# Experts stage: first weights as the stationary side, loaded per tile; second weights resident

### What does this kernel compute?

```python
logits = xt @ Wr + br                                   # 2048 x 8
gate = jnp.max(jax.nn.softmax(logits, axis=-1), axis=-1)
idx = jnp.argmax(probs, axis=-1)                        # one expert for each row
h1 = jnp.maximum(xt @ W1[idx] + b1[idx], 0.0)           # W1[e]: 256 x 1024
y = (h1 @ W2[idx] + b2[idx]) * gate                     # W2[e]: 1024 x 256
x = layernorm(x + y)
```

### What was edited?

The 8 experts' second weights are now the ones kept in SBUF, loaded during the cross-attention. The first weights are loaded tile by tile, 1 MB each, by the expert's number, into one of four buffers. The hidden layer takes a 128 x 128 block of the first weights as the stationary side and the transposed x as the moving side, so that its result comes out transposed, in the two banks that held the transposes of h. The copies of h and its transposes are gone. TensorE, ScalarE and SyncE have their tiles unrolled. `ps_h` is renamed `ps_c` and holds only the counts of the routing. VectorE's part of the stage (`y_out`, `relus`, `total`, `normed` and their order) is otherwise unchanged, and so is GpSimd's.

```diff
...
+W1_BUFS = 4
...
             for e in range(NE):
-                sp.dma_start(expert_w1[:, e, :, :], a["ffn_W1"][e, :, :].rearrange("(k p) f -> p k f", p=P)).then_inc(w1_loaded, 16)
+                sp.dma_start(expert_w2[:, e, :, :], a["ffn_W2"][e, :, :].rearrange("(f p) d -> p f d", p=P)).then_inc(w2_loaded, 16)
...
-        w2 = sb("w2", [P, NE, FT, D])
+        w1 = [sb(f"w1_{i}", [P, KD, F]) for i in range(W1_BUFS)]
...
-        h = sb("h", [P, F])
...
-        ps_h = [ps(f"h_ps{i}", [P, 512]) for i in range(2)]
+        ps_c = [ps(f"c_ps{i}", [P, 512]) for i in range(2)]
         ps_ht = [ps(f"ht{i}", [P, 4, P]) for i in range(2)]
...
-            for e in range(NE):
-                sp.dma_start(w2[:, e, :, :], a["ffn_W2"][e, :, :].rearrange("(f p) d -> p f d", p=P)).then_inc(w_loaded, 16)
+            def load_w1(j):
+                if j >= W1_BUFS:
+
+                    sp.wait_ge(ht_done, 2 * (j - W1_BUFS) + 2)
+                e = sp.value_load(expert[0:1, j:j + 1], min_val=0, max_val=NE - 1)
+                sp.dma_start(w1[j % W1_BUFS][:], a["ffn_W1"][ds(e, 1), :, :].rearrange("o (k p) f -> p (o k) f", p=P)
+                             ).then_inc(w_loaded[j % W1_BUFS], 16)
...
+            sp.wait_ge(expert_ready, 1)
+            for j in range(W1_BUFS):
+                load_w1(j)
             sp.wait_ge(scattered, 16 * NT)
             load(0, 0)
             load(1, 1)
-            tiles_in_pairs(sp, load, 2, TILES - 1)
-            load(TILES - 1, 0)
+            for j in range(2, TILES):
+                load(j, j % 2)
+                if j + 1 >= W1_BUFS and j + 1 < TILES:
+                    load_w1(j + 1)
...
-            def up(j, e):
+            def up(j):
                 pe.wait_ge(xt_copied, j + 1)
+                pe.wait_ge(w_loaded[j % W1_BUFS], 16 * (j // W1_BUFS + 1))
                 for i in range(2):
-                    if not (isinstance(j, int) and j == 0):
-                        pe.wait_ge(h_copied, 2 * j + i - 1)
-                    for k in range(KD):
-                        last = nc.tensor.matmul(ps_h[i][:], x_t[:, k, :],
-                                                w1[:, ds(e, 1), k, i * 512:(i + 1) * 512].rearrange("p o f -> p (o f)"),
-                                                start=(k == 0), stop=(k == KD - 1))
-                    last.then_inc(h_done, 1)
-
-            def h_transposes(j):
-                for i in range(2):
-                    pe.wait_ge(h_copied, 2 * j + i + 1)
-                    if not (isinstance(j, int) and j == 0):
+                    if j:
                         pe.wait_ge(relu_ready, 8 * j + 4 * i - 4)
                     for f in range(4):
-                        last = nc.tensor.transpose(ps_ht[i][:, f, :], h[:, (4 * i + f) * P:(4 * i + f + 1) * P], ident[:])
+                        for k in range(KD):
+                            last = nc.tensor.matmul(ps_ht[i][:, f, :], w1[j % W1_BUFS][:, k, (4 * i + f) * P:(4 * i + f + 1) * P],
+                                                    x_t[:, k, :], start=(k == 0), stop=(k == KD - 1), skip_group_check=True)
                     last.then_inc(ht_done, 1)
...
             pe.wait_ge(expert_ready, 1)
-            e0 = expert_of(0)
             x_transposes(0, 0)
-            up(0, e0)
+            up(0)
             x_transposes(1, 1)
-            h_transposes(0)
-
-            def step(j, u):
-
-
-                e_up, e_down = expert_of(j + 1), expert_of(j)
-                up(j + 1, e_up)
-                x_transposes(j + 2, u)
-                down(j, e_down)
-                h_transposes(j + 1)
-
-
-            pe.wait_ge(w_loaded, 16 * NE)
-            step(0, 0)
-            step(1, 1)
-            tiles_in_pairs(pe, step, 2, TILES - 3)
-            step(TILES - 3, 0)
-            j = TILES - 2
-            e_up, e_down = expert_of(j + 1), expert_of(j)
-            up(j + 1, e_up)
-            down(j, e_down)
-            h_transposes(j + 1)
-            down(j + 1, e_up)
+            for j in range(TILES):
+                if j + 1 < TILES:
+                    up(j + 1)
+                if j + 2 < TILES:
+                    x_transposes(j + 2, j % 2)
+                down(j, expert_of(j))
...
             def x_copy(j):
                 act.wait_ge(xt_done, j + 1)
+                if j:
+
+                    act.wait_ge(ht_done, 2 * j)
                 nc.scalar.activation(x_t[:], ps_x[:, 0, :, :], ACT.Copy).then_inc(xt_copied, 1)
...
-            def h_copies(j):
-                for i in range(2):
-                    act.wait_ge(h_done, 2 * j + i + 1)
-                    nc.scalar.activation(h[:, i * 512:(i + 1) * 512], ps_h[i][:], ACT.Copy).then_inc(h_copied, 1)
-
-            x_copy(0)
-            h_copies(0)
-            keep(0, 0)
-            x_copy(1)
-            keep(1, 1)
-
-            def step(j, u):
-                h_copies(j + 1)
-                x_copy(j + 2)
-                keep(j + 2, u)
-
-            tiles_in_pairs(act, step, 0, TILES - 3)
-            step(TILES - 3, 0)
-            h_copies(TILES - 1)
+            for j in range(TILES):
+                x_copy(j)
+                keep(j, j % 2)
...
```

More of the change, by code:

```diff
@@ L1314, with xattn_stage @@
 FAR = -3.0e38
-def xattn_stage(nc, a, ident, x_rows, expert_w1, routing, logit, xs_dram):
+def xattn_stage(nc, a, ident, x_rows, expert_w2, routing, logit, xs_dram):
     x1_all = x2_all = x_rows[:, :, 0:D]
@@ L1363, in xattn_stage @@
         logits_done, logits_kept = sem("logits_done"), sem("logits_kept")
-        w1_loaded, empty_loaded, emptied = sem("w1_loaded"), sem("empty_loaded"), sem("emptied")
+        w2_loaded, empty_loaded, emptied = sem("w2_loaded"), sem("empty_loaded"), sem("emptied")
         loaded, ctx_loaded, half_ready, bias_ready = sem("loaded"), sem("ctx_loaded"), sem("half_ready"), sem("bias_ready")
@@ L1439, in _ @@
             sp.dma_start(routing["wr"][:], a["ffn_Wr"].rearrange("(k p) e -> p k e", p=P)).then_inc(wr_loaded, 16)
-            sp.dma_start(routing["br"][:], a["ffn_br"].rearrange("(o e) -> o e", o=1).broadcast_to([P, NE])).then_inc(w1_loaded, 16)
+            sp.dma_start(routing["br"][:], a["ffn_br"].rearrange("(o e) -> o e", o=1).broadcast_to([P, NE])).then_inc(w2_loaded, 16)
             for name in ("order", "edges", "index", "mask_strict", "token"):
-                sp.dma_start(routing[name][:], a[name]).then_inc(w1_loaded, 16)
+                sp.dma_start(routing[name][:], a[name]).then_inc(w2_loaded, 16)
             sp.dma_start(routing["empty"][:], a["empty"]).then_inc(empty_loaded, 16)
             for e in range(NE):
-                sp.dma_start(expert_w1[:, e, :, :], a["ffn_W1"][e, :, :].rearrange("(k p) f -> p k f", p=P)).then_inc(w1_loaded, 16)
+                sp.dma_start(expert_w2[:, e, :, :], a["ffn_W2"][e, :, :].rearrange("(f p) d -> p f d", p=P)).then_inc(w2_loaded, 16)
             with sp.Fori(1, B) as b:
@@ L1451, in _ @@
                          routing["empty"][:].unsqueeze(1).broadcast_to([P, TILES, XW])).then_inc(emptied, 16)
-            sp.wait_ge(w1_loaded, 16 * (NE + len(routing) - 2))
+            sp.wait_ge(w2_loaded, 16 * (NE + len(routing) - 2))
             sp.wait_ge(emptied, 16)
@@ L1850, in _, with experts_stage @@
             inverse_deviation(B - 1)
-def experts_stage(nc, a, ident, x_rows, w1, routing, logit, out, xs_dram):
+def experts_stage(nc, a, ident, x_rows, w2, routing, logit, out, xs_dram):
     x2_all = x_rows[:, :, 0:D]
@@ L1898, in experts_stage @@
         b_loaded = sem("b_loaded")
-        w_loaded, ones_ready, half_ready, row_ready = (
-            sem(q) for q in ("w_loaded", "ones_ready", "half_ready", "row_ready"))
+        ones_ready, half_ready, row_ready = (sem(q) for q in ("ones_ready", "half_ready", "row_ready"))
+        w_loaded = [sem(f"w_loaded{i}") for i in range(W1_BUFS)]
         logit_ready = sem("logit_ready")
@@ L1907, in experts_stage @@
         stored = [sem(f"stored{u}") for u in range(2)]
-        h_done, h_copied, ht_done, relu_ready = sem("h_done"), sem("h_copied"), sem("ht_done"), sem("relu_ready")
+        ht_done, relu_ready = sem("ht_done"), sem("relu_ready")
         b1_ready, y_done, y_ready, row_used = (sem(q) for q in ("b1_ready", "y_done", "y_ready", "row_used"))
@@ L1972, in _ @@
             flat = onehot[:].rearrange("p n e -> p (n e)")
-            nc.tensor.matmul(ps_h[0][:, 0:NT * NE], mask_strict[:], flat, start=True, stop=True)
-            nc.tensor.matmul(ps_h[1][:, 0:NT * NE], ones[:], flat, start=True, stop=True).then_inc(counts_done, 1)
+            nc.tensor.matmul(ps_c[0][:, 0:NT * NE], mask_strict[:], flat, start=True, stop=True)
+            nc.tensor.matmul(ps_c[1][:, 0:NT * NE], ones[:], flat, start=True, stop=True).then_inc(counts_done, 1)
             def x_transposes(j, u):
@@ L2126, in _ @@
             dve.wait_ge(counts_done, 1)
-            then(V.tensor_copy(rank[:].rearrange("p n e -> p (n e)"), ps_h[0][:, 0:NT * NE]))
```

(9 more changed lines are left out.)

### What did one profiled run look like?

The page is one execution under the profiler, slowest core; times in us unless marked ns, Lnnn a source line. Parts: engine busy times, 40 slices in busy tenths (PEclk is TensorE's granted clock), DMA queues, the critical chain, the costliest instruction groups (busy, mean ns, idle before and its releaser), DMA issues. The chain is left out here.

```text
span 1188.3 us, 19375 instructions
## 1 busy us (share of the span) xinstructions
PE 999.6 (84%) x6743; PEld 786.8 (66%) x6744; DVE 610.5 (51%) x1498; ACT 461.3 (39%) x1007; POOL 379.5 (32%) x252
## 2 busy tenths in 40 slices
PE   5999889783799999999978788678797516999996
PEld 5455445442699999999967777667576413776674
DVE  4333894794386478323323333057877322555554
ACT  4677556441445455555323333232333101122221
POOL 1377458362352424424001111440411031121122
PEclk9999999887799999999999999899898757999999
DMA  5256566655996755564000000653000191110010
GB/s 184 106 199 218 191 199 215 230 166 179 299 264 176 236 165 168 178 188 130 2 1 1 0 0 0 229 209 98 1 0 1 53 315 41 32 33 30 28 33 1
DMA packets 109261, 142.52 MB, mean 120 GB/s; under 512 B 61441, under 2 KB 85252, under 8 KB 107014
## 3 DMA queue, kind: packets, MB, share of 16 engines
q1 hardware_dynamic: 107318, 137.35, 36.4%
q0 software_dynamic: 1872, 4.22, 1.0%
HBM read 91.22 MB, written 51.22 MB: 120 GB/s over the span
## 5 line engine op out<-in xcount | busy, mean ns | idle before, releaser
L513 PE MATMUL pj_p<-pj_w_qkv,pj_n_t 128*128 128x512 f32 x384 | 174.0, 604 | 1.0 <-ACT pj_act L472 1.0
L513 PEld LDWEIGHTS pj_p<-pj_w_qkv,pj_n_t 128*128 128x128 f32 x384 | 72.1, 195 | 81.0 <-issue 78.3
L472 ACT ACTIVATE pj_act<-pj_p 128x512 f32<-128x512 f32 x96 | 54.9, 594 | 88.5 <-PE pj_p L513 88.4
L1991 PE MATMUL ex_h_ps<-expert_w,ex_x_t 128*128 x184 | 84.5, 603 | 1.4 <-issue 0.9
L1095 POOL TENSOR_TENSOR dl_decay<-dl_gb,mask_far 128x1024 f32<-128x1024 f32 x16 | 37.7, 2355 | 149.5 <-DVE dl_attn_t L1025 126.6
L2010 PE MATMUL ex_y_ps<-ex_w,ex_h_t 128*128 x368 | 83.3, 379 | 2.2 <-DVE ex_h_t L2166 2.2
L2010 PEld LDWEIGHTS ex_y_ps<-ex_w,ex_h_t 128*128 128x128 f32 x368 | 68.2, 190 | 11.2 <-issue 2.9
L416 POOL TENSOR_TENSOR pj_rn<-pj_rn,pj_half 128x16 f32<-128x16 f32 x16 | 46.9, 2930 | 84.5 <-DVE pj_rn L383 84.2
L1234 ACT ACTIVATE ff_g_t<-ff_f,ffn_b 128x128 f32<-128x128 f32 x128 | 36.6, 368 | 79.9 <-PE ff_f L1197 79.9
L2166 DVE TENSOR_SCALAR ex_h_t<-ex_ht,ex_b_now 128x128 f32<-128x128 f32 x184 | 49.7, 343 | 33.1 <-PE ex_ht L2002 30.2
L1197 PEld LDWEIGHTS ff_f<-ff_h_t,ffn_W 128*128 128x128 f32 x512 | 61.0, 196 | 1.9 <-ACT ff_h_t L1227 1.1
(11 more groups left out here) (278 smaller groups left out, 2220.2 us busy)
## 6 DMA issues: line engine op xcount, KB each, us to landing
qkv_dram<-pj_act SPq DMA_DIRECT2D x16, 1536.0 KB, 7.7
pj_decay<-grow_dram SPq DMA_DIRECT2D x16, 512.0 KB, 4.7
kt_dram<-pj_k_t SPq DMA_DIRECT2D x16, 512.0 KB, 6.0
dl_q_in<-qkv_dram SPq DMA_DIRECT2D x16, 512.0 KB, 4.3
dl_gb<-grow_dram SPq DMA_DIRECT2D x16, 512.0 KB, 5.2
dl_k_t<-kt_dram SPq DMA_DIRECT2D x16, 512.0 KB, 7.0
dl_v_in<-qkv_dram SPq DMA_DIRECT2D x16, 512.0 KB, 4.3
expert_w<-in_ffn_W SPq DMA_DIRECT2D x8, 1024.0 KB, 12.2
```

The costliest lines, as they stand in the source:

```text
L472: nc.scalar.activation(act[:, n % SLOTS, j * 512:(j + 1) * 512], proj[(6 * n + c) % 4][:], ACT.Silu).then_inc(act_ready, 1)
L513: last = nc.tensor.matmul(proj[(6 * n + c) % 4][:], n_t[:, n, k, :], w_qkv[:, k, j * 512:(j + 1) * 512], start=(k == 0), stop=(k == KD - 1))
L1991: last = nc.tensor.matmul(ps_h[i][:], x_t[:, k, :], w1[:, ds(e, 1), k, i * 512:(i + 1) * 512].rearrange("p o f -> p (o f)"), start=(k == 0 ...
```

### How fast was the old version?

| what | value |
|---|---|
| median of 3 runs | 1191.93 us |
| the profiled execution's own time | 1190.13 us |
| its span in the profile | 1188.3 us |
| TensorE busy over the span | 999.6 us (84%) |
| VectorE, ScalarE, GpSimd busy | 610.5, 461.3, 379.5 us |
| TensorE busy, 1005.90 to 1165.50 us (20 tiles) | 159.60 of 159.60 us |
| VectorE, ScalarE, GpSimd busy there | 88.86, 35.56, 32.13 us |
| granted TensorE clock there | 1.00 of full speed |
| DMA engines' mean busy share there | 0.10, 29 GB/s |

### What was predicted before the run?

TensorE paced the experts stage before; the change would bare a chain through VectorE's ReLUs. Waits +31 us, stage start perhaps -2, first loads 0 to 2: 1191.9 + 30 = 1222 us, range 1210 to 1233 (8 in 10).

### Faster or slower?

Slower: a run takes 4.5% more time than it did.

The changed kernel takes 1246.1 us, the median of 4 runs (1244.01 to 1251.95), against 1192.3 us for the kernel before (1191.86 to 1197.4). The ratio is 1.0449, with a 95% interval of 1.0402 to 1.0496: slower by 54 us, and above the range that was given, 1210 to 1233. The profiled run took 1244.01 us, its span is 1242.1 us, 53.8 us more than the span before. TensorE's granted clock over the span fell from 0.938 to 0.923.

A forecast was written before the change was run, and what follows sets the result against it.

The forecast's parts named there:

- a wait that was forecast: Experts stage: tile j+2's hidden layer waits for tile j+1's first four ReLUs; +31 us over 21 tiles.
- The sum for a tile without a clock drop: Experts stage: second layer, eviction, ReLUs, restart, hidden layer and x transposes in a bare chain; 9.47 us a tile, 1.49 more.
- The part from second layer to eviction: Experts tile: second layer from its start to the y eviction, 3.77 us.
- from there to the first ReLU: Experts tile, VectorE: from the y eviction to the first ReLU, 0.64 us.
- Hidden layer and x transposes: Experts tile, TensorE: the hidden layer keeps its size in the new form; 3.66 us with x transposes.
- four ReLUs and the restart: Experts tile: four of eight ReLUs 1.1 us, then TensorE's restart with a weight load about 0.3 us.
- the hidden layer was priced at full clock: Experts tile, TensorE: 3.66 us for hidden layer and x transposes, with no term for a clock drop.
- The start of the stage: Start of the experts stage: it loses its h copies and transposes, perhaps -2 us.
- the loads ahead of the first tile: Experts stage: weight loads meet the scatter ahead of the first tile, 0 to 2 us.
- The way to the other side: Experts stage: banks free early, TensorE never waits, 0.87 us less on each of 23 tiles, 1172 us; faster 4%.

The follow-up runs named there:

- run 10: Not a run's label: the text reads "in the profiled run", then "10 of the 21 hidden layers"; that profiled run is the changed kernel's, 1244.01 us.

### Why the direction was right and the size too small

**The main cause of the slowdown is a wait that was forecast.** The new hidden layer writes into the two banks that the ReLUs read, and VectorE does the ReLUs of tile j+1 only behind the eviction of y of tile j. So in 21 of 23 tiles TensorE stood idle for about 2.06 us, 43.2 us in all, and a tile took 9.55 us instead of 7.98. With the hidden layers of odd tiles in two other banks, the weights still streamed, a tile took 7.24 us and the kernel 1179.8 us; with the ReLUs ahead of the eviction and a second buffer for their results, on the same two banks, 1177.9 us. Either removes the wait and turns 54 us lost into 13 to 15 us gained.

**The sum for a tile without a clock drop held.** It was forecast at 9.47 us from one second layer to the next and measured 9.55. The part from second layer to eviction (3.77 us) and from there to the first ReLU (0.64) were exact. Hidden layer and x transposes were carried over from the old form at 3.66 us and took 3.86; four ReLUs and the restart were put at 1.4 and took 1.28. Of the restart's 0.3 us no row had shown anything; it took 0.14 (from 1033.99, the end of the fourth ReLU, to 1034.13). Over 21 tiles the wait cost 33.0 us, where 31 had been forecast. The Trainium skill, on the page "PSUM — Partial Sum Buffer", section "Summary: rules for kernel authors", tells one to let matmuls write to a different bank (or at least a different quadrant) than the one being read, guarded by semaphores. The trace shows the rule at work: with the other pair of banks the next hidden layer ran at 1032.47 us while the ReLUs read at 1033.43.

**The step that failed: the hidden layer was priced at full clock.** The sum took 3.66 us for it and the x transposes in every tile, as if the idle time ahead of it were only idle time. In the profiled run 10 of the 21 hidden layers behind the wait took 5.43 us instead of 3.81, with a granted clock that fell from 1.00 to 0.50 in the first 1.5 us of each and stayed there for about 3.3 us: 16.2 us in all. With the wait filled by 8 matmuls of no use, the tiles kept their 9.55 us, no hidden layer was slow, and the kernel took 1228.9 us, 17.2 less. With 19 of the 23 weight loads left out, 8 were still slow and the time was 1244.8 us, so the loads don't bring the clock down. The Trainium skill, on "TensorE: Matmul & The Clock Gate", section "A second HAM failure mode: psum-queue depth-cycling", describes a bfloat16 kernel that cycles through its PSUM banks and whose short idle times between groups of matmuls make the clock swing between half and full. The trace here agrees for a float32 kernel: the clock fell to 0.50 in the hidden layers of 10 tiles of 21 and stayed at 1.00 in the other 11. Had the forecast priced this, it would have come to about 1238 us (1222 and 16.2); most of what is left to 1246 is the next miss.

**A smaller miss: what moving a load does to another stage.** Nothing was put down for the cross-attention, where 8 MB of second weights now come instead of 8 MB of first weights. The kernel before with only that swapped took 1.0043 times the time of the kernel before (1.0021 to 1.0065), about 5 us. In the traces with this load in that stage the stage is longer by 3 to 7 us, and part of it is the same kind of loss: one of VectorE's instructions runs beside one of GpSimd's and takes 0.94 us instead of 0.47, TensorE waits 2.45 us instead of 1.93, and the 16 matmuls behind the wait take 4.65 us at a granted clock of 0.63 instead of 3.01 at 1.00. That makes about 2 of the 5 us, read from traces and not tested by a run; the rest is open.

**What held besides.** The start of the stage lost 1.5 us (2 forecast), and the loads ahead of the first tile cost 0.6 (0 to 2 forecast). The way to the other side, banks that come free early enough for TensorE never to wait, was named with 1172 us and didn't come about; with the hidden layers on two pairs of banks in turn the kernel took 1179.8, of which about 5 us are the swapped load and 3 the 7.24 us of a tile instead of 7.1.

### What carries over to other kernels?

When a step is taken out of a pipeline, list the buffers that it stood between: the transposes of h cost TensorE 0.87 us a tile, and with the copy of h they also kept the hidden layer off the banks that VectorE reads. Either another pair of buffers, or the consumer's work moved ahead of what waits for the producer (with a second buffer for its results), would have kept the gain. And price a new regular wait of TensorE twice, once for its length (2.06 us) and once for the matmuls behind it, which here took 1.62 us more in about half the cases; a filler inside the wait shows how much of the loss is of the second kind.

### What did the runs show of the hardware?

Idle stretches of nearly the same length, about 2 us, in one kernel with the same work around them, were followed by a granted clock of 0.50 in 10 tiles and of 1.00 in 11: low in the first two, and after that never in two tiles running. The clock didn't always fall while TensorE was idle: in the tile whose hidden layer starts at 1043.68 us it fell with the start, in the one at 1073.94 about 0.4 us later. The changed kernel's four runs span 8 us, with the clock over the span at 0.923 in the two fastest and 0.916 in the slowest; only one of them has a trace, so that the number of slow hidden layers makes the difference is not shown. TensorE at work without a gap for 150 us kept 1.00 in the kernel before and in the one with four banks, at 31 and at 158 GB/s of DMA. Weight-stationary pieces of 128 columns (32 for a tile) cost nearly the same as 8 of 512: 3.79 us with the x transposes where nothing waits, against 3.66. And the first weights' loads, 1 MB each with the expert's number from a register, landed in 5.1 us (median) and never held a tile up. A VectorE multiplication of 128 x 512 took 0.94 us where it ran beside a GpSimd subtraction of 128 x 256; the pair that it belongs to took 1.34 us, and the three other pairs of the same trace 0.87 each.
